# A two-pass graph layer on TensorE: where ScalarE issues its loads, six load buffers in the first half of the first pass, and split products in the second

**Profiler page.** How to read it: one execution, slowest core, us unless ns; L and a number is a source line. 1 busy time by engine, 2 the same in 40 slices (tenths; PEclk the granted TensorE clock), 3 DMA queues, 4 the chain that set the end, 5 groups by cost and what they waited for, 6 DMA issues and landing times.

```text
span 1722.1 us, 17203 instructions
## 1 busy us (share of the span) xinstructions
PE 1649.3 (96%) x5312; PEld 985.6 (57%) x5312; DVE 1239.0 (72%) x1085; ACT 301.8 (18%) x401; POOL 579.4 (34%) x922
## 2 busy tenths in 40 slices
PE   5899999999999999999999999997799999999996
PEld 2344545656666667676777878885344444444442
DVE  4667776777877879787787979886926856675663
ACT  0000110211221223223233324332000000000000
POOL 2033034042250422404040505064306535645363
PEclk9999999999999999999999999998899999999998
DMA  9999999899898878878777776779999999999950
GB/s 268 318 288 281 272 296 245 225 269 260 241 240 237 237 213 219 246 201 227 201 220 203 194 217 181 202 190 264 290 316 349 270 332 337 278 340 316 297 170 13
DMA packets 475947, 428.84 MB, mean 249 GB/s; under 512 B 54288, under 2 KB 472976, under 8 KB 475856
## 3 DMA queue, kind: packets, MB, share of 16 engines
q1 hardware_dynamic: 235584, 207.98, 44.5%
q10 hardware_dynamic: 235440, 207.92, 43.5%
q0 software_dynamic: 4832, 11.84, 2.2%
HBM read 419.40 MB, written 8.13 MB: 248 GB/s over the span
## 4 chain that ended last, share of the span: by engine, by line
PE 86%; ACTq 5%; DMA 4%; DVE 2%; issue 1%; POOL 1%; ACT 1%; POOLq 0%
PE sums L334 85%; ACTq L308 4%; DMA a_full<-adj 4%; PE fin L388 2%; DVE a_lo L471 1%; DVE a_full L466 1%; ACTq L314 1%; ACT a_hi L405 0%; ACT part L419 0%; POOL sq L267 0%; DMA y_out<-y 0%; POOL y_out L617 0%; POOL sq L264 0%; POOL v L286 0%; ACT act_out L433 0%
## 5 line engine op out<-in xcount | busy, mean ns | idle before, releaser
L466 DVE STREAM_TRANSPOSE a_full<-a_full 128x1024 f32<-128x1024 f32 x608 | 736.4, 1227 | 228.5 <-DMA a_full<-adj 226.5
L334 PE MATMUL sums<-a_full,x_full 128*128 128x512 f32 x1464 | 639.4, 594 | 25.9 <-DVE a_full L466 25.9
L334 PEld LDWEIGHTS sums<-a_full,x_full 128*128 128x128 f32 x1464 | 277.7, 191 | 365.5 <-issue 354.9
L405 ACT ACTIVATE a_hi<-a_full 128x1024 fp32r<-128x1024 f32 x240 | 248.8, 1058 | 632.4 <-PE sums L334 288.0
L471 DVE TENSOR_TENSOR a_lo<-a_full,a_hi 128x1024 fp32r<-128x1024 f32 x240 | 311.5, 1298 | 60.2 <-ACT a_hi L405 60.1
L573 POOL DMA_DIRECT2D partial<-part x15 | 9.9, 658 | 623.0 <-ACT part L419 623.0
L334 PE MATMUL sums<-a_hi,x_lo 128*128 128x512 f32 x480 | 199.4, 415 | 14.1 <-ACT a_hi L405 14.1
L334 PE MATMUL sums<-a_lo,z_hi 128*128 128x512 f32 x480 | 193.9, 404 | 6.2 <-DVE a_lo L471 6.1
L334 PE MATMUL sums<-a_lo,x_hi 128*128 128x512 f32 x480 | 192.2, 400 | 0.0
L334 PE MATMUL sums<-a_hi,x_hi 128*128 128x512 f32 x480 | 190.8, 398 | 0.0
L334 PE MATMUL sums<-a_hi,z_hi 128*128 128x512 f32 x480 | 189.5, 395 | 0.0
(11 more groups left out here) (67 smaller groups left out, 1034.0 us busy)
## 6 DMA issues: line engine op xcount, KB each, us to landing
a_full<-adj SPq DMA_DIRECT2D x1208, 128.0 KB, 5.4
a_full<-adj ACTq DMA_DIRECT2D x1208, 128.0 KB, 6.1
in_z_hi<-adj SPq DMA_DIRECT2D x120, 128.0 KB, 7.2
in_z_hi<-adj ACTq DMA_DIRECT2D x120, 128.0 KB, 8.4
in_z_lo<-adj SPq DMA_DIRECT2D x120, 128.0 KB, 7.2
in_z_lo<-adj ACTq DMA_DIRECT2D x120, 128.0 KB, 7.9
in_x_hi<-adj SPq DMA_DIRECT2D x88, 128.0 KB, 7.8
in_x_hi<-adj ACTq DMA_DIRECT2D x88, 128.0 KB, 8.4
```

The lines of the kernel that those rows point to most:

```text
L334: return nc.tensor.matmul(dst, left, right, start=start, stop=False, skip_group_check=True)
L405: nc.scalar.activation(high_of(pair), pair_of(a_full, unit), ACT.Copy).then_inc(hi_done, 1)
L466: nc.vector.transpose(chunk, chunk).then_inc(turned, 1)
```

**Starting point.**

| what | before |
|---|---|
| median time of 3 runs | 1731.18 us |
| the profiled execution's own time, and its span | 1723.88 us, 1722.1 us |
| TensorE busy | 1649.3 us (96%) |
| VectorE, ScalarE, GpSimd busy | 1239.0, 301.8, 579.4 us |
| granted clock of TensorE, mean | 0.988 |
| TensorE idle for a transpose of VectorE, first 120 us | 25.9 us in 6 waits, the longest 18.0 us |
| one low part on VectorE (128 x 1024) | 1298 ns |
| one transpose on VectorE (128 x 1024) | 1227 ns |
| SyncE's queue waiting for a free buffer, 1300 to 1650 us | 144.4 us in 48 waits |

**Task.**

```python
def layer0(X, A, w, W):              # X: 8192 x 128
    agg = relu((A @ X) @ W)
    s = sigmoid(w)[:, None]
    return s * agg + (1 - s) * X

def layer1(z, A, W):
    return relu((A / sum(A, axis=1)) @ (z @ W)) + 1e-4

z = layernorm(x + layer0(x, adj, w, W_agg))
out = layernorm(z + layer1(z, adj, weight))
```

**Modification.** The first pass gets six buffers while the row block is at most 8: `a_full` and the upper halves of `x_hi`, `z_hi` and `z_lo`. The second pass has seven buffers instead of nine, since the upper halves of `z_hi` and `z_lo` stay in use: the odd column blocks 9, 11 and 13 (their first two units) and 15 (all four) are split there, with a high part by ScalarE and a low part by VectorE, and three products instead of a whole one. On ScalarE, the loads that take over the room of x or z parts come at the earliest four units after their last use and five units after the load ahead of them. Transposes of these groups are placed 20 units ahead instead of 12. The last row block of z gets its high and low parts too.

```diff
+NSECOND = 7
+UPPER_TO = NB // 2
+FAR_AHEAD = 20
+def split_second(c, t):
+    return c > NB // 2 and c % 2 == 1 and (t < 2 or c == NB - 1)
-        self.split = self.both
+        self.split = self.both or (group.second and split_second(c, t))
...
-    in_order = [3, 4, 5] + [(n_first + k) % NBUF for k in range(NBUF)] + [6, 7, 8]
+    upper = [0, 1, 2, 6, 7, 8]
+    in_order = [3, 4, 5] + [(n_first + k) % NBUF for k in range(NBUF)] + [6]
     for g in groups:
-        k = in_order[(g.n - n_first) % NALL] if g.second else g.n % NBUF
+        if g.second:
+            k = in_order[(g.n - n_first) % NSECOND]
+        else:
+            k = upper[g.n % len(upper)] if g.r <= UPPER_TO else g.n % NBUF
...
+    def taken_over(g):
+        k = place[g.n]
+        if not g.second or k < NBUF or (before[g.n] and before[g.n].second):
+            return None
+        return (0, NB // 2) if k < 6 else (NB // 2, NB)
+    def free_at(g):
+        at = before[g.n].first + before[g.n].units if before[g.n] else 0
+        if taken_over(g):
+            at = max(at, max(last_use[c] for c in range(*taken_over(g))) + 4)
+        return at
     loads_at, at = {}, 0
-    for g in groups[NBUF:]:
-        if before[g.n]:
-            at = max(at, before[g.n].first + before[g.n].units)
+    for g in groups[len(upper):]:
+        at = max(at + 5, free_at(g)) if taken_over(g) else max(at, free_at(g))
         loads_at.setdefault(at, []).append(g)
     chunk_at = {}
+    at = -FAR_AHEAD
     for g in groups:
+        far = g.second or g.r <= UPPER_TO
         for t in range(UT):
-            chunk_at.setdefault(g.first - TURN_AHEAD + t * len(g.cols), []).append((g, t))
+            at = max(at, g.first - (FAR_AHEAD if far else TURN_AHEAD) + t * len(g.cols))
+            chunk_at.setdefault(at, []).append((g, t))
...
-            elif k >= NBUF:
-                last = NB // 2 * ((k - NBUF) // 3 + 1) - 1
-                queue.wait_ge(mul_done, last_use[last] + 1 if last < NB - 1 else ends[NB - 1] + 1)
+            if taken_over(g):
+                queue.wait_ge(mul_done, max(last_use[c] for c in range(*taken_over(g))) + 1)
                 if k % 3:
-                    queue.wait_ge(z_ready, min(last + 1, NB - 1))
+                    queue.wait_ge(z_ready, min(taken_over(g)[1], NB - 1))
...
-            for g in groups[:NBUF]:
+            for g in groups[:len(upper)]:
                 load_x(act, g, 1)
                 load_half(act, g, 1)
...
-                if r < NB - 1:
-                    step(g.tensor_tensor(z_hi[:, r], y[:, :, :], wide_zero, ALU.add))
-                    step(g.tensor_tensor(z_lo[:, r], y[:, :, :], z_hi[:, r].bitcast(F32), ALU.subtract))
-                else:
+                step(g.tensor_tensor(z_hi[:, r], y[:, :, :], wide_zero, ALU.add))
+                step(g.tensor_tensor(z_lo[:, r], y[:, :, :], z_hi[:, r].bitcast(F32), ALU.subtract))
+                if r == NB - 1:
                     step(g.tensor_copy(x_full[:, r], y[:, :, :]))
```

More of the change, by code:

```diff
@@ L223, in wide, with room @@
             return ap.unsqueeze(2).to_broadcast([P, UT, D])
-        def room(g):
+        def room(g, low=False):
             k = place[g.n]
             if k < NBUF:
-                return a_full[:, k, :]
+                return (a_lo if low else a_full)[:, k, :]
             half = NB // 2 * ((k - NBUF) // 3)
-            there = (in_x_hi, in_z_hi, in_z_lo)[k % 3]
+            there = ((x_hi, z_hi, z_lo) if low else (in_x_hi, in_z_hi, in_z_lo))[k % 3]
             return there[:, half:half + NB // 2].rearrange("p c t d -> p (c t d)")
@@ L242, in pair_of @@
             size = STRIPS * g.units * Q
-            rows = a[:, place[g.n], 0:size].rearrange("p (s k) -> p s k", s=STRIPS)
+            rows = a[:, 0:size].rearrange("p (s k) -> p s k", s=STRIPS)
             return rows[:, :, unit.at * Q:(unit.at + 2) * Q].rearrange("p s (t k) -> p t s k", t=2)
@@ L359, in multiply @@
                 hi = a_hi[:, pair % NHI, t % 2, :]
-                lo = unit_of(a_lo[:, place[g.n], :], unit)
+                lo = unit_of(room(g, low=True), unit)
                 if unit.both and t == 0:
@@ L404, in high @@
                     act.wait_ge(mul_done, split[pair - NHI] + 2)
-                nc.scalar.activation(high_of(pair), pair_of(a_full, unit), ACT.Copy
+                nc.scalar.activation(high_of(pair), pair_of(room(unit.group), unit), ACT.Copy
                                      ).then_inc(hi_done, 1)
@@ L470, in low @@
                 dve.wait_ge(hi_done, pair + 1)
-                nc.vector.tensor_tensor(pair_of(a_lo, unit), pair_of(a_full, unit),
+                nc.vector.tensor_tensor(pair_of(room(unit.group, low=True), unit),
+                                        pair_of(room(unit.group), unit),
                                         high_of(pair).bitcast(F32), ALU.subtract
@@ L505, in inverse @@
                                          ).then_inc(inv_done, 1)
-            for u in range(-TURN_AHEAD, NU + TAIL):
+            for u in range(-FAR_AHEAD, NU + TAIL):
                 for g, t in chunk_at.get(u, []):
```

**Estimate beforehand.** The prediction took TensorE to set the time almost everywhere, with two large losses at the boundary between the passes. Its terms, 30 + 21 + 4 − 6 = 49 us saved, gave 1682 us, range 1664 to 1706.

**Outcome.** Run time went down by 1.3%.

The changed kernel takes 1703.16 us (median of 4 runs, 1702.52 to 1706.0), beside 1729.34 us for the kernel before in the same series: ratio 0.9865, 95% interval 0.9846 to 0.9883. It is faster by 26 us, or 1.35%: clear of the noise, but less than the 2% that counts as faster here.

A forecast was written before the change was run, and what follows sets the result against it.

The forecast's parts named there:

- The boundary: Between the passes, ScalarE issues 24 loads in a row; spacing the groups by five units removes 30 of 38 us.
- The clock term: At the boundary, 102 products between the waits take 0.29 us each, full-speed ones 0.233 us: about 6 us more.
- The split in the second pass: In the second pass, 136 of 544 units become three products each, 0.16 us saved per unit: 21 us.
- What was deducted for VectorE, the loads and seven buffers: Second pass: more VectorE low parts, about 5% more load traffic and seven buffers instead of nine give back 6 us.
- The strongest way to a slower kernel: Second pass bound by VectorE's queue and loads, 5 us waits in eight pairs, boundary still waiting for z: near 1745 us.
- The six buffers of the first pass: At the start TensorE loses 25.9 us to transposes, 18.0 us being the first load; more buffers reach the rest: 4 us.

**Why the prediction was right on the direction and wrong on the size.**

The forecast was a fall of 49 us, the measured one is 26 us. The forecast gave a faster kernel a chance of 0.94; the time did fall, clear of the noise, but by 1.35%, less than the 2% that counts as faster here. The main cause of the measured gain is the spacing of ScalarE's loads at the boundary between the two passes over the matrix: put alone into the kernel before, it makes it faster by 24 us (1701.9 us beside 1726.16), as much as the whole change. The split of products in the second pass, from which 21 us were expected, gave nothing.

In what follows a split unit of the matrix has a high part, made by ScalarE, and a low part, made by VectorE from it. The boundary and the second pass are measured on TensorE, from the start of one row block's dense layer (the small product that ends a row block) to that of another: the boundary from the last row block but one of the first pass to its last, the second pass from there to its own last.

- **The boundary, counted as 30 us, measured as 23.** The mechanism was right: ScalarE issued 24 loads in a row, twice, and made neither high parts nor row sums meanwhile. The size was read from the wrong view. The chain of waits runs through these issues for 14.4 and 14.6 us, and the prediction counted 15 and 17 us without products. TensorE's own waits there were 11.5 and 10.4 us: when a run of issues began, TensorE still had work made ready before. With the spacing one wait of 1.3 us is left. About 2 us more came behind the boundary: with the spacing alone the second pass takes 472.8 us instead of 474.7, and in the kernel before TensorE began it at half clock, after its second wait (the eight products of the dense layer took 2.08 us at a granted clock of 0.50, and take 0.89 us in the changed kernel).
- **The clock term, 6 us, was largely a mixing of two kinds of product.** The prediction compared 102 products in 29.73 us between the two waits with the 0.233 us of the fast type, but the second pass begins within them, and a record of a whole float32 product takes 0.429 us: the last 7.90 us are about 18 such records, 3.6 us above the price of as many fast ones. The trace has 12 products at the half clock after the first wait; they take 4.85 us where 12 × 0.233 = 2.8 us is full speed. That is 2 us.
- **The split in the second pass, counted as 21 us, gave none: the step that failed.** The cost of products was right; with the split and its high parts made two units earlier the second pass is 17.4 us shorter than without the split (455.4 and 472.8 us). As the change has it, it is 4.4 us longer (477.2). The prediction charged ScalarE's new work by its duration, on an engine that was busy for 18% of the span, and did not look at its place in ScalarE's order. In 13 of the 16 row blocks a high part stands behind the eight load issues of a group, 3.8 us; then come 1.07 us for it and 1.24 us for the low part, and TensorE waits, 18.1 us in all with what follows from it. With the high parts placed two units earlier, ahead of the loads, the waits fall to 2.9 us and the kernel to 1682.58 us. With ScalarE's loads placed two units later instead, behind the high part, it takes 1683.36 us. With the high parts one unit earlier, this one still behind the loads, it stays at 1705.4 us.
- **What was deducted for VectorE, the loads and seven buffers, 6 us, was not lost there.** With the high parts ahead of the loads VectorE is busy for 93% of a stretch and the loads move 327 GB/s while TensorE is busy for all of it. Seven buffers without the split take 472.8 us for the second pass, nine took 474.7 before and take 472.8 with the spaced loads. The strongest way to a slower kernel, a second pass bound by VectorE and the loads, did not come.
- **The six buffers of the first pass, counted as 4 us, gave 2 to 4.** The dense layer of row block 14, the milestone ahead of the boundary, starts 2.3 us earlier than before; and without the split it starts 3.9 us earlier than in the kernel with the spacing alone. Two executions differ there by about 2 us, so the size is not shown better than that. The way there differs from the one foretold: the first row block ends 8 us later (its dense layer at 102.4 us instead of 94.3), in part because ScalarE's copy of its sums stands behind further load issues (TensorE waits 3.8 us for it), and row blocks 1 to 4 win it back. The rest of the late start was not tested.

With its high parts ahead of the loads the change is 44 us faster than the kernel before, near the 49 us forecast. But that is not the kernel that was forecast, and it comes near partly because errors cancel: the boundary was counted 5 to 7 us too high, the split 4 us, and the deduction of 6 us stood against nothing.

**What to carry to other kernels.**

An engine that both issues loads and feeds the bottleneck is judged by the order of its work, not by its busy share: for each piece that it adds, look at what stands ahead of it, and place what the bottleneck waits for ahead of a group of issues. A chain of waits tells who was late; how much it cost is in the waits of the engine that was held up. Before a mean over a stretch is compared with a unit cost, make sure that the stretch holds one kind of work.

**What the runs showed of the hardware.**

A load issue holds ScalarE's order up for about 0.47 us (eight took 3.77 us at 1422 us of the changed kernel), and an activation behind eight of them starts that much later, though the engine shows as idle. At another place the same eight took longer: 6.08 us at 1239 us of the changed kernel, where single issues took up to 1.48 us. Its timeline of ScalarE, and below it the engines' busy us in the two stretches (TensorE, its weight loads, VectorE, ScalarE, GpSimd, each with a count), then granted clock, DMA share and GB/s:

```profile
1239.16 6.08 ACTq L341 DMA_DIRECT2D a_full<-adj  x8
...
1422.07 3.77 ACTq L341 DMA_DIRECT2D a_full<-adj  x8
```

```profile
1239.16:1245.24 6.08, 6.08 (x18) 3.17 (x17) 6.08 (x8) 0.00 (x0) 0.00 (x0) 1.00 1.09 343
1422.07:1425.84 3.77, 3.77 (x11) 1.78 (x10) 0.78 (x1) 0.00 (x0) 3.40 (x5) 1.00 1.11 345
```

The loads moved 343 and 345 GB/s, so the traffic does not tell the two apart; why the issues took longer is open.

After the first wait at the boundary of the kernel before, in which TensorE was busy for 0.42 us of 11.90, it ran at a granted clock of 0.50, the lower of its two levels (1.2 GHz), and then at 1.00 (2.4 GHz). After the second wait it ran at 0.50 again, over the eight products of the dense layer (the last line). The engines' busy us by stretch, with the same columns:

```profile
1173.60:1185.50 11.90, 0.42 (x2) 0.00 (x0) 0.00 (x0) 1.05 (x2) 1.63 (x2) 0.63 1.11 337
1185.55:1190.40 4.85, 4.85 (x12) 3.80 (x13) 4.85 (x5) 1.85 (x2) 0.00 (x0) 0.50 1.11 343
1190.63:1196.00 5.37, 5.37 (x25) 4.34 (x24) 4.26 (x5) 2.12 (x2) 1.57 (x1) 1.00 1.13 292
...
1230.82:1232.90 2.08, 2.08 (x9) 2.08 (x10) 2.08 (x3) 0.44 (x1) 1.32 (x2) 0.50 1.12 338
```

In the second stretch a product starts about every 0.43 us, in the third every 0.233 us. The Trainium skill ("TensorE: Matmul & The Clock Gate", section "Wait — 56ns, not 53.3ns?") gives 426.7 ns between products of 512 columns at 1.2 GHz, which the trace agrees with, and 215.7 ns at 2.4 GHz, where this float32 type measured 233 ns; the measurement decides.
